# The recurrence of an RWKV layer written on the ratio of its two sums, on eight cores

### What does this kernel compute?

```python
xn = layernorm(x)                                 # x: 8 x 2048 x 1024
r, k, v = mix_r @ W_r.T, mix_k @ W_k.T, mix_v @ W_v.T   # mix_* of xn and xn shifted by one step
def step(carry, kv):                              # over 2048 steps, for each of 1024 channels
    a, b = carry; kt, vt = kv
    p = max(b, kt + u); e1 = exp(b - p); e2 = exp(kt + u - p)
    out = (e1 * a + e2 * vt) / (e1 + e2 + EPS)
    ww = b + w; p2 = max(ww, kt)                  # w = -exp(time_decay)
    e1b = exp(ww - p2); e2b = exp(kt - p2)
    return (e1b * a + e2b * vt, p2 + log(e1b + e2b + EPS)), out
rwkv = sigmoid(r) * outs
s = groupnorm_over_heads(rwkv) @ W_o.T
g = silu(down(silu(gate(q(xn))) * up(q(xn))))     # q: blockwise FP4 of activations and weights
y = x + s * g
```

### What does the change do?

The state is kept as rho = b shifted by the clamped key, so that rho(t) = d(t) (rho(t-1) + 1) with d = exp(fall of the key - e^decay). The fall is a subtraction of neighbouring keys on GpSimd. The second scan keeps w = gamma w + v with v straight from PSUM, where gamma = min(beta(t-1), 1) rho(t). The output's denominator, ln(rho + kappa), and the sigmoid's, ln(1 + exp(-r)), are added on GpSimd and go through one exp. No activation in the recurrence uses the sigmoid table. TensorE makes r of a chunk ahead of its k, one chunk early. The transposes of the activations through DRAM use one buffer in place of two. The first maximum is taken three mixes earlier.

```diff
     def act_S():
-        # exps(n):     Y = relu(k + bias); EK = exp(Y - 30); Y = exp(30 - Y)
-        # sigmoids(c): RG = sigmoid(r), both halves
-        # betas(n):    BE = relu(Y - 1); BE = ln(BE + 1); BE = exp(-BE)
-        # shares(n):   SS = ln(cexp Y + 1 + EPS); SS = exp(-SS)
-        # squares(n):  square of nrm, summed
+        # clamped(n):  KY = relu(k + bias)
+        def falls(n):
+            act.wait_ge(fall_ready, n + 1)
+            act.activation(DK[h][:, :], DK[h][:, :], AF.Exp, bias=ne1[:, c:c + 1]).then_inc(dk_ready, 1)
+        def opened(n):
+            act.wait_ge(r_done, n + 1)
+            act.activation(LW[n % 4][:, :], P0[:, HS * h:HS * (h + 1)], AF.Exp, scale=-1.0).then_inc(er_ready, 1)
+        def open_log(n):
+            act.activation(LW[n % 4][:, :], LW[n % 4][:, :], AF.Ln, bias=ones1[:, 0:1]).then_inc(lw_ready, 1)
+        def betas(n):
+            act.wait_ge(rho_scanned, n + 1)
+            act.activation(BE[:, lo:lo + HS], RH[n % 2][:, :], AF.Ln, bias=tiny[:, 0:1]).then_inc(be_step, 1)
+            share_log(n)      # LZ = ln(RH + kapd)
+            act.activation(BE[:, lo:lo + HS], BE[:, lo:lo + HS], AF.Exp, scale=-1.0).then_inc(beta_ready, 1)
+        def weights(n):
+            act.wait_ge(sum_ready, n + 1)
+            act.activation(LW[n % 4][:, :], LW[n % 4][:, :], AF.Exp, scale=-1.0).then_inc(weight_ready, 1)
+        for c in range(1, NCh):
+            n = 2 * c
+            if c >= 2:
+                clamped(n)
+                clamped(n + 1)
+            open_log(n + 1)
+            falls(n)
+            falls(n + 1)
+            opened(n + 2)
+            betas(n)
+            opened(n + 3)
+            betas(n + 1)
+            open_log(n + 2)
+            weights(n)
+            squares(n - 2)
+            squares(n - 1)
+            weights(n + 1)
     def vec_S():
-        # per half: b_scan, ratio, shared_v, a_scan, differences (2 x 512),
-        #           shared (2 x 512), summed (2 x 512), gated
+        def rho_scan(n):
+            vec.tensor_tensor_scan(RH[h][:, :], DK[h][:, :], DK[h][:, :], init, OP.mult, OP.add)
+        def factor(n):
+            vec.scalar_tensor_tensor(GA[h][:, :], BE[:, lo:lo + HS], 1.0, RH[h][:, :], OP.min, OP.mult)
+        def w_scan(n):
+            vec.tensor_tensor_scan(WS[h][:, :], GA[h][:, :], P1[:, HS * h:HS * (h + 1)], init, OP.mult, OP.add)
+        def numerator(n):
+            vec.scalar_tensor_tensor(GA[h][:, :], P1[:, HS * h:HS * (h + 1)], kapn[:, c:c + 1], WS[h][:, :],
+                                     OP.mult, OP.add)
+        def gated(n):
+            vec.scalar_tensor_tensor(nrm[:, HS * n:HS * (n + 1)], GA[h][:, :], 1.0, LW[n % 4][:, :], OP.mult,
+                                     OP.mult, accum_out=rsum[:, n:n + 1])
+        for c in range(1, NCh):
+            n = 2 * c
+            factor(n - 1)
+            if c >= 2:
+                maxima(c)
+            gated(n - 2)
+            w_scan(n - 1)
+            numerator(n - 1)
+            rho_scan(n)
+            gated(n - 1)
+            rho_scan(n + 1)
+            factor(n)
+            w_scan(n)
+            numerator(n)
     def pool_S():
-            pool.tensor_scalar(AL[h][:, :], Yt[h][:, :], 1.0, 0.0, OP.min, OP.max).then_inc(alpha_ready, 1)
+        def fall(n):
+            pool.tensor_tensor(DK[n % 2][:, :], KY[:, lo:lo + HS], KY[:, lo + 1:lo + 1 + HS],
+                               OP.subtract).then_inc(fall_ready, 1)
+        def summed(n):
+            pool.tensor_tensor(LW[n % 4][:, :], LW[n % 4][:, :], LZ[n % 2][:, :], OP.add).then_inc(sum_ready, 1)
+        # per chunk: fall(n), fall(n + 1), the loads of weights, summed(n), summed(n + 1)
     def pe_S():
-        # per chunk: k, v, r
+        for c in range(1, NCh):
+            values(c, 0)
+            if c + 1 < NCh:
+                receptances(c + 1)     # each half waits for clamped (or opened) of the chunk before
+                keys(c + 1)            # each half waits for opened(c + 1)
+            values(c, 1)
     def sp_S():
-        # two buffers xqs, the next transpose issued ahead of the store
+        # one buffer xqs: transpose, store, transpose, store
```

More of the change, by code:

```diff
@@ L27 @@
 KCLAMP = 30.0
+TINY = 1e-18
+BEFORE = -1000.0
 bf16np = ml_dtypes.bfloat16
@@ L127, in build_nc @@
     decay_done = sem("decay_done")
+    bonus_exp = sem("bonus_exp")
     def pool_consts():
@@ L134, in vec_memsets @@
     def vec_memsets():
-        for dst, val in ((ones1, 1.0), (eps1, 1.0 + EPS), (neg1, -1.0), (lneps, LN_EPS),
-                         (kcl, KCLAMP), (nkcl, -KCLAMP), (big, BIG), (nbig, -BIG)):
+        for dst, val in ((ones1, 1.0), (tiny, TINY), (lneps, LN_EPS), (big, BIG), (nbig, -BIG)):
             vec.memset(dst[:, :], val).then_inc(const_set, 1)
@@ L172, in build_nc @@
     base_y = nc.sbuf_base
[L173 to L176, removed]
+    KY = sb("KY", [128, S + 1])
+    DK = [sb(f"DK{b}", [128, HS]) for b in range(2)]
+    LZ = DK
+    RH = [sb(f"RH{b}", [128, HS]) for b in range(2)]
     base_w = nc.sbuf_base
[L178 to L182, removed]
+    BE = sb("BE", [128, S + 1])
+    GA = [sb(f"GA{b}", [128, HS]) for b in range(2)]
+    WS = [sb(f"WS{b}", [128, HS]) for b in range(2)]
+    LW = [sb(f"LW{b}", [128, HS]) for b in range(4)]
     end_w = nc.sbuf_base
-    xqs = [sb(f"xqs{b}", [128, D], BF16) for b in range(2)]
+    xqs = sb("xqs", [128, D], BF16)
     XW = S + OFF
@@ L241, in build_nc @@
     kbia_ready = sem("kbia_ready")
+    edge_set2 = sem("edge_set2")
     y_ready = sem("y_ready")
[L243 to L248, removed]
+    fall_ready = sem("fall_ready")
+    dk_ready = sem("dk_ready")
+    rho_scanned = sem("rho_scanned")
     be_step = sem("be_step")
     beta_ready = sem("beta_ready")
[L251 to L257, removed]
+    lz_ready = sem("lz_ready")
+    er_ready = sem("er_ready")
+    lw_ready = sem("lw_ready")
+    sum_ready = sem("sum_ready")
+    weight_ready = sem("weight_ready")
+    factor_ready = sem("factor_ready")
+    w_scanned = sem("w_scanned")
+    num_ready = sem("num_ready")
     rw_ready = sem("rw_ready")
     rw_squared = sem("rw_squared")
-    zero_set = sem("zero_set")
-    xq_turned = [sem("xq_turned0"), sem("xq_turned1")]
-    xqT_out = [sem("xqT_out0"), sem("xqT_out1")]
+    xq_turned = sem("xq_turned")
+    xqT_out = sem("xqT_out")
     NH = 2 * NCh
@@ L352, in act_R @@
                 act.wait_ge(diff_ready, m + 1)
+            if m == 2 * NCh + 5:
+                act.wait_ge(edge_set2, 1)
+                clamped(0)
+                clamped(1)
             if m >= 4:
@@ L356, in act_R, with clamped @@
                            scale=tmx[w][:, j:j + 1]).then_inc(mA_ready, 1)
+    def clamped(n):
+        c, h = n // 2, n % 2
+        act.wait_ge(kbia_ready, c + 1)
+        if c >= 1:
+            act.wait_ge(fall_ready, 2 * c)
+        if c >= 2:
+            act.wait_ge(rw_squared, 2 * c - 2)
+        act.activation(KY[:, 1 + HS * h:1 + HS * (h + 1)], P0[:, HS * h:HS * (h + 1)], AF.Relu,
+                       bias=kbia[:, c:c + 1]).then_inc(y_ready, 1)
     def maxima(c):
@@ L506, in vec_R @@
                 vec_consts()
+            if p == 5:
+                vec_bonus()
         vec.wait_ge(edge_set, NCh)
@@ L527, in vec_R, with load_w @@
                 mixed(m)
-            if m == 2 * NCh + 2:
+            if m == 2 * NCh - 1:
                 maxima(0)
-    def load_w(c):
-        for w in "kvr":
+    def load_w(c, ws="kvr"):
+        for w in ws:
             pool.dma_start(wch[w][c % 2][:, :].rearrange("p (j n) -> p j n", j=NCh),
@@ L553, in pool_S @@
     def pool_S():
-        for n in range(NH):
-            h = n % 2
-            pool.wait_ge(alpha0, n + 1)
-            if n >= 2:
-                pool.wait_ge(a_scanned, n - 1)
-            pool.tensor_scalar(AL[h][:, :], Yt[h][:, :], 1.0, 0.0, OP.min, OP.max).then_inc(alpha_ready, 1)
-            if h == 1 and n // 2 + 2 < NCh:
-                pool.wait_ge(r_done, n + 1)
-                load_w(n // 2 + 2)
+        def fall(n):
+            lo = HS * (n % 2)
+            pool.wait_ge(y_ready, n + 1)
+            if n == 0:
+                pool.wait_ge(edge_set2, 1)
+            if n >= 2:
+                pool.wait_ge(sum_ready, n - 1)
+            pool.tensor_tensor(DK[n % 2][:, :], KY[:, lo:lo + HS], KY[:, lo + 1:lo + 1 + HS],
+                               OP.subtract).then_inc(fall_ready, 1)
+        def summed(n):
+            pool.wait_ge(lw_ready, n + 1)
+            pool.wait_ge(lz_ready, n + 1)
+            pool.tensor_tensor(LW[n % 4][:, :], LW[n % 4][:, :], LZ[n % 2][:, :], OP.add).then_inc(sum_ready, 1)
+        for c in range(NCh):
+            n = 2 * c
+            fall(n)
+            fall(n + 1)
+            if c + 2 < NCh:
+                pool.wait_ge(k_done, n + 2)
+                pool.wait_ge(r_done, n + 2)
+                load_w(c + 2, "rk")
+            if 1 <= c and c + 1 < NCh:
+                pool.wait_ge(v_done, n)
```

(182 more changed lines are left out.)

107 lines of the change are left out of this document (39 added, 68 removed).

### What does the profiler show before the change?

The page is one execution under the profiler, slowest core; times in us unless marked ns, Lnnn a source line. Parts: engine busy times, 40 slices in busy tenths (PEclk is TensorE's granted clock), DMA queues, the critical chain, the costliest instruction groups (busy, mean ns, idle before and its releaser), DMA issues.

```text
span 941.7 us, 11046 instructions; the slowest of 8 cores (933.8 to 941.7 us)
## 1 busy us (share of the span) xinstructions
PE 712.8 (76%) x3206; PEld 325.9 (35%) x3266; DVE 812.7 (86%) x704; ACT 640.6 (68%) x559; POOL 265.3 (28%) x263
## 2 busy tenths in 40 slices
PE   0000368677887760989999999999999896599998
PEld 0000123223332320475444444444444342144443
DVE  5999999999889998999999999999999999483542
ACT  6986987898788985487777777787777654431111
POOL 3752011222112120012443444443443440111210
PEclk9999989888988885899999999999999998699999
DMA  8994548331233069595576757676767969989982
GB/s 205 180 259 133 132 115 153 34 34 14 20 34 34 1 191 210 168 277 127 161 209 168 212 152 187 176 196 163 211 168 187 251 182 307 282 179 327 312 285 101
DMA packets 215739, 158.64 MB, mean 168 GB/s; under 512 B 179824, under 2 KB 180592, under 8 KB 215680
## 3 DMA queue, kind: packets, MB, share of 16 engines
q1 hardware_dynamic: 178736, 110.39, 46.5%
q0 software_dynamic: 34640, 36.80, 17.1%
q10 hardware_dynamic: 2304, 10.75, 3.3%
HBM read 92.37 MB, written 36.70 MB: 137 GB/s over the span
## 4 chain that ended last, share of the span: by engine, by line
DVE 39%; issue 21%; ACT 16%; PE 11%; DMA 7%; SPq 5%; DVEq 1%; ACTq 0%; POOL 0%; POOLq 0%
DVE AM L1219 11%; DVE QO L1241 10%; PE P L1278 10%; DVE RA L1231 5%; SPq L288 2%; DVE At L702 2%; DVE kmax L360 2%; ACT BE L626 2%; ACT BE L624 2%; DMA s_d<-sR 2%; ACT RG L617 2%; SPq L989 1%; DMA xt<-x 1%; DVE SA L1225 1%; DMA XB<-wd 1%
## 5 line engine op out<-in xcount | busy, mean ns | idle before, releaser
L1105 PE MATMUL P<-wT,xqT 128*128 128x512 bf16 (+1 forms) x1510 | 309.6, 365 | 10.5 <-ACT sE L1151 5.1
L1105 PEld LDWEIGHTS P<-wT,xqT 128*128 128x128 bf16 x1536 | 151.0, 99 | 168.4 <-issue 25.2
L569 PE MATMUL P<-mix_k,wk 128*128 128x512 bf16 x249 | 71.5, 452 | 150.5 <-DVE mix_k L477 108.5
L1278 PE MATMUL P<-wdT,hqT 128*128 128x512 bf16 x690 | 159.6, 392 | 23.1 <-DMA hqT<-hqT_d 10.6
L1127 ACT ACTIVATE XB<-XB,big 128x2048 f32<-128x2048 uint16 (+2 forms) x56 | 110.5, 1974 | 69.3 <-DVE XB L1233 48.0
L1219 DVE TENSOR_REDUCE AM<-XB 128x128 f32<-128x2048 f32 (+2 forms) x56 | 125.5, 2241 | 11.7 <-DMA XB<-wd 11.7
L1233 DVE SCALAR_TENSOR_TENSOR XB<-XB,RA 128x2048 f32<-128x2048 f32 (+2 forms) x56 | 126.3, 2255 | 5.8
L1241 DVE SCALAR_TENSOR_TENSOR QO<-QU,SA 128x2048 bf16<-128x2048 bf16 (+2 forms) x56 | 125.8, 2247 | 0.7 <-ACT QU L1132 0.7
L1132 ACT ACTIVATE QU<-XB,nbig 128x2048 uint16<-128x2048 f32 (+2 forms) x56 | 110.4, 1972 | 8.2
L1044 POOL TENSOR_TENSOR XB<-GS,sE 128x768 f32<-128x768 f32 x44 | 79.9, 1816 | 119.5 <-DVE QO L1241 119.4
L1278 PEld LDWEIGHTS P<-wdT,hqT 128*128 128x128 bf16 x704 | 70.3, 100 | 112.4 <-issue 35.0
(11 more groups left out here) (121 smaller groups left out, 909.8 us busy)
## 6 DMA issues: line engine op xcount, KB each, us to landing
XB<-wg SPq DMA_DIRECT2D x22, 512.0 KB, 4.2
XB<-wu SPq DMA_DIRECT2D x22, 512.0 KB, 4.0
hqT_d<-HT POOLq DMA_DIRECT2D x44, 256.0 KB, 2.8
xt<-x SPq DMA_DIRECT2D x16, 512.0 KB, 9.1
s_d<-sR POOLq DMA_DIRECT2D x16, 512.0 KB, 6.9
XB<-wd SPq DMA_DIRECT2D x16, 512.0 KB, 4.6
xL<-x SPq DMA_DIRECT2D x32, 256.0 KB, 7.4
sL<-s_d POOLq DMA_DIRECT2D x32, 256.0 KB, 7.4
```

What stands on the lines that cost most here:

```text
L569: last = pe.matmul(ps[:, p_off + 512 * q:p_off + 512 * (q + 1)], wch[w][c % 2][:, 128 * j:128 * (j + 1)], mix[w][:, S * j + t_off + 512 * ...
L1105: last = pe.matmul(ps[:, 1024 * g + w * a:1024 * g + w * (a + 1)], xqT[:, D * (ti + a) + 128 * j:D * (ti + a) + 128 * (j + 1)], wT[n % 3][ ...
L1278: last = pe.matmul(bank(k), hqT[i][:, 128 * n:128 * (n + 1)], wdT[:, D * n + HF * q:D * n + HF * (q + 1)], start=(n == 0), stop=(n == NNC ...
```

### How long did it take before?

| | before |
|---|---|
| median of the runs | 947.88 us |
| the profiled execution's own time, slowest core's span | 941.7 us |
| VectorE (DVE) busy | 812.7 us, 86% |
| TensorE (PE) busy | 712.8 us, 76% |
| ScalarE (ACT) busy | 640.6 us, 68% |
| GpSimd (POOL) busy | 265.3 us, 28% |
| chain that ended last, by engine | DVE 39%, issue 21%, ACT 16%, PE 11%, DMA 7% |
| granted clock of TensorE, both dies | 0.936 and 0.943 of full speed |

### What did the forecast say?

It took VectorE to bound the recurrence, then ScalarE and TensorE together at 23.5 us a chunk. Six loop chunks give 34 us, the last 5 and the first about 5: 44 us on the path, hence 904 us, range 889 to 925.

### Faster or slower?

Change in run time: -4.1%.

The changed kernel takes 909.49 us (median of five runs, 905.05 to 930.93) where the kernel before takes 947.88. The ratio is 0.959, with a 95% interval of 0.954 to 0.964: faster by 4.1%.

A forecast was written before the change was run, and what follows sets the result against it.

The forecast's parts named there:

- first step: In the recurrence: VectorE, busy 26.67 of a chunk's 29.17 us, is the limit, so the change must cut its work.
- VectorE is the limit there, so its work is what the change must cut.: Recurrence chunk of 29.17 us: VectorE busy for 26.67, ScalarE 24.37, TensorE 23.31, so VectorE was taken as the limit.
- 8.4 us less, 18.3 us busy: VectorE per recurrence chunk: 13.2 us of passes removed, 4.8 us of factors and numerators added, leaving 18.3 us busy.
- The limit so moves from VectorE to ScalarE and TensorE together: Recurrence chunk after the change: ScalarE some 22 us with gaps and TensorE 23.3 us set it, 23.5 us with waits.
- ScalarE at 19.6 us: ScalarE per recurrence chunk: two activations and both table loads go, 4.8 us less, 19.6 us busy, some 22 with gaps.
- 23.3 us at a granted clock of 0.88: TensorE per recurrence chunk: work stays at 23.3 us at that clock, with fewer waits; 21 us at full clock.
- a chunk of 23.5 us: Recurrence: with waits a chunk takes 23.5 us, 5.7 us less for each of six loop chunks.
- The sum: Recurrence gains: six loop chunks 34 us, last chunk 5 us, first chunk about 5 more; 44 us on the path.
- Nothing in the last stage changes.: Last stage: unchanged, starting when the recurrence ends, so the recurrence's 44 us gain lies on the path.
- The way to the other side: Recurrence: GpSimd falls and sums take twice the estimate, chunk 30.5 us, time 958 us; slower by over 1% 0.04.
- The serial transposes: Transposes of the activations through DRAM: made serial, they have over 100 us of slack.

### Why the prediction came out right, and which of its steps didn't

The main cause: the change removed a ring of waits between ScalarE and VectorE that had set each chunk of the recurrence, and it cut the work of VectorE that would have set it next. A ring is a chain of work across engines that closes on itself from chunk to chunk. Together these took a chunk from 29.3 to 21.7 us. The ring, in the kernel before: maximum of the keys on VectorE, clamp on ScalarE, then 21.2 us of ScalarE without a pause until beta of the second half is ready, then 7.7 us of VectorE (product with v, scan, difference, the next maximum). With two of VectorE's passes left out of the old kernel (4.9 us per chunk) a chunk took 29.25 us and the kernel 947.25: no gain, as VectorE waited 4.9 us more for ScalarE. With the change in place and VectorE's work put back to nearly the old amount (25.6 us busy for 26.7), a chunk took 27.0 us and the kernel 943.75. So of the 7.6 us per chunk some 2.3 came without a notable cut of VectorE's work, and 5.3 with the cut.

That VectorE limits the new chunk is shown: 4.9 us more of its work made the chunk 5.3 us longer. The ring of the old chunk is read from the trace, and taking VectorE's work away bears it out; no run shortened ScalarE's part of it in the old kernel and nothing else. The new chunk also needs its early release of the half of PSUM that k and r share: with only ScalarE's two reads of r put late, a chunk took 27.2 us and the kernel 936.92 (the kernel before took 943.94 beside it).

The predicted 904 us (889 to 925) held the 909.49 measured, but its first step was wrong, and that it held is in part luck: the recurrence gave 5.4 us more than forecast, and the last stage took 13.4 back in the profiled execution.

Point by point:

- "VectorE is the limit there, so its work is what the change must cut." This step failed. VectorE was busy for 26.67 of 29.17 us, but it was not what the chunk waited for; the ring above was. A busy share of 91% hid it. The sign was in two short waits in each chunk, of VectorE for beta (0.98 us) and of ScalarE for the maximum (3.5 us). TensorE's wait of some 6 us per chunk, the longest of the three busy engines, was not part of it: the k behind it took from 8.4 to 10.0 us, the maximum of k never waited for it, and the chunk stayed at 29.17 us.
- "8.4 us less, 18.3 us busy" for VectorE. It measured 5.9 less and 20.77 busy. The removed passes were right; one of the two factors (the products of beta and the scanned sum) takes 3.10 us in place of 1.22 as it meets a sum on GpSimd, which is 1.9 of the 2.5 us missed. The Trainium skill, SBUF — State Buffer, section "SBUF: two separate sides", describes the port pair that VectorE and GpSimd share as an exclusive lock, which a VectorE operation with two SBUF inputs takes against a GpSimd operation that reads SBUF: the operation that comes second fully blocks. This case's trace agrees: the factor with two SBUF inputs ended 1.09 us after GpSimd's sum had.
- "The limit so moves from VectorE to ScalarE and TensorE together." This failed too. VectorE took the place of the ring and set the chunk: 20.77 us busy of 21.64, with one regular wait of 0.3 us, the rest short gaps between its own instructions. The maximum started 3.6 us after k's end, so TensorE was not waited for; TensorE itself waited 0.8 us per chunk for the clamp behind the maximum. Its three products at 21.2 us lie close under VectorE.
- ScalarE at 19.6 us: it measured 18.47. That its table loads matter was right: with the sigmoid's table back in the new order the chunk took 25.4 us. The Trainium skill, ScalarE: Activation LUTs, section "What ACT_TABLE_LOAD costs", has about 1283 ns for the load and a drain of about 1380 ns on top. The trace has the 1.28 us; the next activation starts 0.01 us behind it, so no drain shows here.
- TensorE at "23.3 us at a granted clock of 0.88", and with it a chunk of 23.5 us. This term was too large: with TensorE's wait in a chunk down to 0.8 us the granted clock stayed at 1.00 of full speed, its highest level (2.4 GHz), the products took 7.07 us each for k, v and r, 21.2 together, and the chunk 21.7. With the shared half freed late, the clock was back at 0.87 and k at 9.46 us in most chunks.
- The sum. Six periods were to give 34 us; the period from chunk 1 to 2 grew by 12.1 and the five behind it gave 38.0, so 25.9. The start (to chunk 1) was to give 5 and gave 18.4, the last chunk 5 and gave 5.1. In all 49.4 for 44. Chunks 0 and 1 mostly traded: in the new order r of chunks 0 and 1 follow each other ahead of v and of r and k of chunk 2, and VectorE waits 4.2 us for beta and 7.0 for the weights there.
- "Nothing in the last stage changes." This failed: it grew by 13.4 us on the slowest core and by 7.0 in the mean of the eight, which range from 567.3 to 573.7 us before and from 571.2 to 587.1 after. At its start 3.8 us are the wait for the projection's weights, whose load stands behind two sums on GpSimd and is issued 9 us ahead of the recurrence's end where it was 18. With the load moved up these 3.8 us came back there, but the kernel (908.98 us) can't be told from the changed one. Why the stage grows stays open. That it starts earlier doesn't explain it: with the shared half freed late it started 34 us later than in the changed kernel and took 578.1 us in the mean, and with VectorE's work put back 41 us later and 574.5, where three kernels with the old recurrence took 570.0 to 570.6. So it goes with something in the changed code. The wait of the last silu for its output buffer to be stored, 14.4 us before and 34.6 after on the slowest cores, doesn't explain it: as the mean of eight cores it is 27.4 before, 35.1 after, and 32.4 in the old kernel with two passes left out, whose last stage didn't grow.
- The way to the other side, GpSimd at twice the estimate: its falls took 1.9 us and its sums 2.7, against 2.4 estimated. The contention was there, at 1.9 us per chunk on VectorE, and far too small to turn the sign. The serial transposes never appeared in a wait: the last was stored at 187 us and its result was fetched at 302.

### What carries over to other kernels?

An engine at 90% in a stage is not yet its limit. To find the limit, take an instruction that repeats in each chunk and follow it back, at each step to what it waited for or, where it didn't wait, to the instruction ahead of it on its engine, until the walk comes round; the links must add up to the period. Here it goes maximum, clamp, ScalarE's work up to beta, VectorE's product, scan and difference, maximum: 29.2 us. The longest wait need not lie on this way: TensorE's 6 us did not, and its k could take 8.4 or 10.0 us without moving the chunk. Work beside the ring is free to remove and brings nothing. Where ring and busiest engine lie close, as 29.2 and 26.7 us here, a change has to cut both, and then several limits wait close together (here VectorE's 20.8 us with its gaps, and TensorE's 21.2). Where a buffer is released early, look at every in-order queue for another ring before moving anything.

### What did the runs show of the hardware?

- VectorE and GpSimd, each with two inputs in SBUF, didn't overlap: a pass of 1.22 us took 3.10 us beside a sum, and the sum took 3.05 us in place of 2.41. The profile counts the blocked time as busy.
- TensorE's granted clock was 1.00 over five chunks in which it waited 0.8 us at a time, and 0.88 and 0.87 in kernels in which it waited 6 us, or 4.0, once a chunk. The product behind the pause took up to 10.0 us where it takes 7.07. A pause doesn't fix the clock alone: with the shared half freed late, k took 9.54 us behind a wait of 3.98 us and, three chunks later on the same core, 7.07 us behind 3.99; the granted clock of these chunks was 0.88 and 1.00.
- A load of ScalarE's table took 1.28 us, and the activation behind it started at once.
